# Weights staged apart from the reloaded rows, and the start of the aggregation interleaved with the last attention pairs

## The edit

The raw weights get 1 KB per partition of their own, in a part of the fp8 adjacency buffer that isn't written before step 2's far tiles; the two conversions that write there first now wait for the split. The split into high and low fp16 parts moves from pair 4 to pairs 11 and 13. The reload of x for step 0 no longer waits for the split, and that of step 7 goes to a part of the far buffer. On TensorE, 16 matmuls of the first aggregation group (row tile 2, chunks 0 to 15) go ahead of the last pair's attention products, and the remaining parts of this group are placed in another order between the transposes and products of steps 5 to 7. ScalarE, VectorE and GpSimd take the work of these steps in the matching order.

```diff
--- before.py
+++ after.py
@@ -34,6 +34,8 @@
     RING += [("product", EARLY - 1, 1)]
+    LATE = [("h2", 5), ("product", 5, 0), ("product", 5, 1), ("h2", 6), ("h2", 7),
+            ("product", 6, 0), ("product", 6, 1), ("product", 7, 0), ("product", 7, 1)]
     AT = {item: i for i, item in enumerate(RING)}
@@ -98,6 +100,7 @@
         ones_w = early(6, P)
+        w_in = early(5, 2 * D)
@@ -114,7 +117,7 @@
-        w_in = x_again[:, 0:2 * D]
+        x_last = far[:, 0:ROWS]
         w_hi, w_lo = w_parts[:, 0:2 * D], w_parts[:, 2 * D:4 * D]
@@ -180,17 +183,17 @@
-        def late_bank(i):
-            return 6 + i % 2
+        def late_bank(*item):
+            return 6 + LATE.index(item) % 2
...
-            return 5 + AT["h2", s] % 3 if s < EARLY else late_bank(3 * (s - EARLY))
+            return 5 + AT["h2", s] % 3 if s < EARLY else late_bank("h2", s)
...
-            return 5 + AT["product", s, i] % 3 if s < EARLY else late_bank(3 * (s - EARLY) + 1 + i)
+            return 5 + AT["product", s, i] % 3 if s < EARLY else late_bank("product", s, i)
@@ -259,6 +262,7 @@
         s_xr = sem("x_loaded_again")
+        s_xr_last = sem("last_x_loaded_again")
         s_out = sem("out_stored")
@@ -329,10 +333,12 @@
+                if s == NS - 1:
+                    sp.wait_ge(s_pvt, NT - 1)
+                    sp.dma_start(by_tile(x_last), x_v[:, s * TPS:(s + 1) * TPS, :]).then_inc(s_xr_last, 16)
+                    return
                 if s >= 1:
                     sp.wait_ge(s_evac, 2 * s)
-                else:
-                    sp.wait_ge(s_wsplit, 1)
                 sp.dma_start(by_tile(x_again[:, :]), x_v[:, s * TPS:(s + 1) * TPS, :]).then_inc(s_xr, 16)
@@ -431,6 +437,7 @@
                     pool.wait_ge(s_mean, 1)
+                    pool.wait_ge(s_wsplit, 1)
                 pool.tensor_scalar(far_adj(k, adj_tb), stage[:, 2 * TILE:3 * TILE].rearrange("p (t c) -> p t c", t=TPS),
@@ -482,9 +489,11 @@
                         convert_far(k + LEAD)
-                for done in range(NS - 2):
+                for done in range(NS - 3):
                     if k == FIRST[done + 1] + 3:
                         scales_of_x2(done)
+                if k == FIRST[NS - 1]:
+                    scales_of_x2(5)
             scales_of_x2(6)
@@ -528,6 +537,7 @@
                     act.wait_ge(s_mean, 1)
+                    act.wait_ge(s_wsplit, 1)
                 act.activation(far_adj(k, adj_tb), stage[:, 3 * TILE:4 * TILE].rearrange("p (t c) -> p t c", t=TPS),
@@ -609,15 +619,15 @@
             second_h(5)
+            second_h(6)
             h2_high(5)
-            second_h(6)
             second_high(5, 0)
             second_high(5, 1)
+            second_h(7)
             h2_high(6)
+            h2_high(7)
             second_high(6, 0)
             second_high(6, 1)
-            second_h(7)
-            h2_high(7)
             second_high(7, 0)
@@ -734,10 +744,14 @@
                 then(dve.reciprocal(rden, den_s))
-                dve.wait_ge(s_xr, 16 * (s + 1))
+                if s == NS - 1:
+                    dve.wait_ge(s_xr_last, 16)
+                else:
+                    dve.wait_ge(s_xr, 16 * (s + 1))
+                rows_before = x_last if s == NS - 1 else x_again[:, :]
                 for t in range(TPS):
                     ins = dve.scalar_tensor_tensor(x_row(s * TPS + t), acc(s, t, 0, D), rden[:, t:t + 1],
-                                                   x_again[:, t * D:(t + 1) * D], ALU.mult, ALU.add)
+                                                   rows_before[:, t * D:(t + 1) * D], ALU.mult, ALU.add)
                     if t % 2 == 1:
@@ -800,10 +814,14 @@
-            def split_weights():
+            def weights_high():
                 dve.wait_ge(s_w, 32)
-                then(dve.tensor_scalar(w_hi, w_in, WS, None, ALU.mult))
+                return step_of(dve.tensor_scalar(w_hi, w_in, WS, None, ALU.mult))
+            def weights_low(done):
+                dve.wait_ge(s_step, done)
                 dve.scalar_tensor_tensor(w_lo, w_in, WS, w_hi, ALU.mult, ALU.subtract).then_inc(s_wsplit, 1)
@@ -853,8 +871,10 @@
                         unit_low(k // 2 + 2)
-                    if k == 4:
-                        split_weights()
+                    if k == 11:
+                        split = weights_high()
+                    if k == 13:
+                        weights_low(split)
                     for g in range(EARLY):
@@ -876,10 +896,15 @@
-            for s in range(EARLY, NS):
-                h2_low(s)
-                second_rows(s, 0)
-                second_rows(s, 1)
+            h2_low(5)
+            second_rows(5, 0)
+            second_rows(5, 1)
+            h2_low(6)
+            h2_low(7)
+            second_rows(6, 0)
+            second_rows(6, 1)
+            second_rows(7, 0)
+            second_rows(7, 1)
@@ -964,17 +989,17 @@
-            def late_free(i):
-                pe.wait_ge(s_elo, 2 * NP)
-                pe.wait_ge(s_h2_lo, EARLY)
-                pe.wait_ge(s_tab2, 2 * EARLY)
-                if i >= 2:
-                    before = i - 2
-                    if before % 3 == 0:
-                        pe.wait_ge(s_h2_lo, EARLY + before // 3 + 1)
-                    else:
-                        pe.wait_ge(s_tab2, 2 * EARLY + before // 3 * 2 + before % 3)
+            def late_free(*item):
+                at = LATE.index(item)
+                if at < 2:
+                    pe.wait_ge(s_elo, 2 * NP)
+                    pe.wait_ge(s_h2_lo, EARLY)
+                    pe.wait_ge(s_tab2, 2 * EARLY)
+                elif LATE[at - 2][0] == "h2":
+                    pe.wait_ge(s_h2_lo, LATE[at - 2][1] + 1)
+                else:
+                    pe.wait_ge(s_tab2, 2 * LATE[at - 2][1] + LATE[at - 2][2] + 1)
@@ -982,7 +1007,7 @@
                 else:
-                    late_free(3 * (s - EARLY))
+                    late_free("h2", s)
                 for t in range(TPS):
@@ -992,7 +1017,7 @@
                 else:
-                    late_free(3 * (s - EARLY) + 1 + i)
+                    late_free("product", s, i)
                 if s == 0 and i == 0:
@@ -1064,6 +1089,22 @@
                     last.then_inc(s_hsum, 1)
+            ALL = range(TPS)
+            def aggregate(g, t, b):
+                at = (g * T + b) * ROWS + t * P
+                return pe.matmul(ps[:, agg_bank(g, t), 0:TW], adj_t[:, at:at + P], tab(b), start=(b == 0),
+                                 stop=(b == T - 1))
+            def first_group(tiles, a, b):
+                pe.wait_ge(s_tab2, b // 2)
+                for chunk in range(a, b):
+                    for t in tiles:
+                        last = aggregate(0, t, chunk)
+                return last
@@ -1086,6 +1127,10 @@
                         h2_products(g, after - 1)
+                if k == NP - 1:
+                    pe.wait_ge(s_far, NT)
+                    first_group([2], 0, 16)
                 if PAIR[k][2]:
@@ -1095,46 +1140,26 @@
-            ALL = range(TPS)
+            pe.wait_ge(s_evac, 2 * (NS - 1))
+            first_group([0, 1], 0, 16)
+            h2_transposes(5)
+            first_group([3], 0, 16)
+            h2_products(5, 0)
+            h2_products(5, 1)
+            h2_transposes(6)
+            first_group(ALL, 16, 20)
+            h2_transposes(7)
+            h2_products(6, 0)
+            h2_products(6, 1)
+            first_group(ALL, 20, 24)
+            h2_products(7, 0)
+            h2_products(7, 1)
+            first_group(ALL, 24, 28)
+            first_group(ALL, 28, T).then_inc(s_agg, 1)
+            pe.wait_ge(s_evac, 2 * NS)
             pe.wait_ge(s_adjd, NP)
...
             pe.wait_ge(s_adjt_a, NT // 2)
-            def aggregate(g, t, b):
-                at = (g * T + b) * ROWS + t * P
-                return pe.matmul(ps[:, agg_bank(g, t), 0:TW], adj_t[:, at:at + P], tab(b), start=(b == 0),
-                                 stop=(b == T - 1))
-            def first_group(a, b):
-                for chunk in range(a, b):
-                    if chunk % 2 == 0:
-                        pe.wait_ge(s_tab2, chunk // 2 + 1)
-                    for t in ALL:
-                        last = aggregate(0, t, chunk)
-                return last
-            pe.wait_ge(s_elo, 2 * NP)
-            pe.wait_ge(s_evac, 2 * (NS - 1))
-            pe.wait_ge(s_tab2, 2 * EARLY)
-            first_group(0, 8)
-            h2_transposes(5)
-            first_group(8, 12)
-            h2_products(5, 0)
-            h2_products(5, 1)
-            h2_transposes(6)
-            first_group(12, 16)
-            h2_products(6, 0)
-            h2_products(6, 1)
-            h2_transposes(7)
-            first_group(16, 24)
-            h2_products(7, 0)
-            h2_products(7, 1)
-            first_group(24, T).then_inc(s_agg, 1)
-            pe.wait_ge(s_evac, 2 * NS)
             for g in range(1, NS - 1):
```

## What the kernel has to compute

```python
h = relu(layernorm(x))
n = norm(h, axis=1, keepdims=True)
cos = beta * (h @ h.T) / (n @ n.T + 1e-7)
P = softmax(cos + (1 - adj) * -1e9, axis=1)
x = x + P @ h
h = relu(layernorm(x))
deg = clip(sum(adj, axis=1), 1)
x = x + h @ W_self + (adj @ h / deg) @ W_neigh
```

## Baseline

| what | us |
|---|---|
| time, median of 3 runs | 511.92 (511.32 to 511.96) |
| the profiled execution's own time | 511.28 |
| its span | 509.5 |
| busy: TensorE, VectorE, ScalarE, GpSimd | 470.9, 283.5, 286.1, 287.8 |
| TensorE waits from 375 us on, longest four | 2.0, 1.9, 1.3, 0.7 |

### Its profile

The page is one execution under the profiler, slowest core; times in us unless marked ns, Lnnn a source line. Parts: engine busy times, 40 slices in busy tenths (PEclk is TensorE's granted clock), DMA queues, the critical chain, the costliest instruction groups (busy, mean ns, idle before and its releaser), DMA issues.

```text
span 509.5 us, 12408 instructions
## 1 busy us (share of the span) xinstructions
PE 470.9 (92%) x5200; PEld 394.4 (77%) x5200; DVE 283.5 (56%) x701; ACT 286.1 (56%) x425; POOL 287.8 (56%) x251
## 2 busy tenths in 40 slices
PE   1668969999999999999999999998987899999997
PEld 1636858888888788788888887886776788888886
DVE  6975644666656657656856585675765312222222
ACT  2878845786796677877498769777762200000000
POOL 3889846787797667976589659867762000000000
PEclk9799997999999999999999999999999999999999
DMA  8058274645676536784478357565200000000000
GB/s 250 24 195 284 87 278 162 222 146 200 209 255 244 192 126 225 230 283 154 153 241 276 140 169 242 191 208 170 80 5 22 2 22 22 22 22 23 21 21 22
DMA packets 31548, 74.37 MB, mean 146 GB/s; under 512 B 2560, under 2 KB 15104, under 8 KB 31488
## 3 DMA queue, kind: packets, MB, share of 16 engines
q1 hardware_dynamic: 31488, 73.54, 42.7%
HBM read 71.43 MB, written 2.10 MB: 144 GB/s over the span
## 4 chain that ended last, share of the span: by engine, by line
PE 82%; DVE 7%; DMA 3%; POOL 3%; issue 3%; ACT 2%; SPq 0%; POOLq 0%; DVEq 0%; ACTq 0%
PE ps L1108 22%; PE ps L952 16%; PE ps L963 9%; PE ps L1056 6%; PE ps L1053 6%; PE ps L1055 6%; PE ps L1030 5%; PE ps L1033 5%; PE ps L1032 5%; DMA stage<-in_adj_dram 2%; DVE far L786 1%; DVE adj_t L663 1%; DVE word L776 1%; DVE adj_t L642 1%; ACT word L554 1%
## 5 line engine op out<-in xcount | busy, mean ns | idle before, releaser
L417 POOL TENSOR_TENSOR near<-word,adj_t 128x1024 f32<-128x1024 f32 x72 | 145.1, 2015 | 75.7 <-DVE word L776 73.0
L554 ACT ACTIVATE word<-ps,small 128x512 f16<-128x512 f32 x144 | 135.2, 939 | 79.7 <-PE ps L952 76.7
L776 DVE TENSOR_TENSOR word<-ps,word 128x512 f16<-128x512 f32 x144 | 106.1, 737 | 100.2 <-ACT ps L555 100.2
L952 PE MATMUL ps<-unit_t 128*128 128x512 f16 x432 | 107.9, 381 | 10.2 <-DVE word L776 10.2
L1108 PE MATMUL ps<-table,adj_t 128*128 128x257 f16 x1024 | 114.4, 274 | 0.1
L1108 PEld LDWEIGHTS ps<-table,adj_t 128*128 128x128 fp8e4 x1024 | 99.9, 98 | 13.8 <-issue 0.3
L555 ACT ACTIVATE ps<-ps,small 128x512 f32<-128x512 f32 x144 | 107.0, 743 | 0.0
L1053 PE MATMUL ps<-table,near 128*128 128x129 f16 x576 | 102.8, 219 | 3.0 <-POOL near L417 1.3
L1056 PE MATMUL ps<-table,near 128*128 128x129 f16 x576 | 102.9, 222 | 0.0
L1055 PE MATMUL ps<-table,near 128*128 128x128 f16 x576 | 102.7, 219 | 0.0
L1030 PE MATMUL ps<-table,far 128*128 128x129 f16 x448 | 81.0, 221 | 0.2
(11 more groups left out here) (87 smaller groups left out, 446.5 us busy)
## 6 DMA issues: line engine op xcount, KB each, us to landing
stage<-in_adj_dram SPq DMA_DIRECT2D x128, 512.0 KB, 4.4
x_sb<-in_x_dram SPq DMA_DIRECT2D x4, 512.0 KB, 6.0
x_again<-in_x_dram SPq DMA_DIRECT2D x8, 256.0 KB, 5.4
out_dram<-x_sb SPq DMA_DIRECT2D x7, 256.0 KB, 3.8
out_dram<-x_sb SPq DMA_DIRECT2D x1, 192.0 KB, 2.0
x_again<-in_L_gnn_W_neigh_dram SPq DMA_DIRECT2D x1, 64.0 KB, 5.7
x_again<-in_L_gnn_W_self_dram SPq DMA_DIRECT2D x1, 64.0 KB, 4.1
out_dram<-x_sb SPq DMA_DIRECT2D x1, 64.0 KB, 1.5
```

Source lines behind the costliest of these rows:

```text
L417: pool.tensor_tensor(ring(near, k), ring(word, k), adj_t[:, near_adj(k)], ALU.mult).then_inc(s_near, 1)
L554: act.activation(half(word16, k, c, 0, HIGH, TPS), score(k, c), ACT.Exp, bias=exp_bias, scale=exp_scale)
L776: dve.tensor_tensor(half(word16, k, c, 0, LOW, TPS), score(k, c), half(word16, k, c, 0, HIGH, TPS), ALU.subtract).then_inc(s_elo, 1)
L952: ins = pe.matmul(score(k, c), j, rows, start=i == 0, stop=i == 2)
```

## On the chip

The edit saved 2.2% of the run time.

| | before | after |
|---|---|---|
| time, median of 4 runs | 511.94 us (511.32 to 512.40) | 500.50 us (500.21 to 501.44) |
| ratio | | 0.978, 95% interval 0.9764 to 0.9797 |
| span of the profiled execution | 509.5 us | 498.4 us |
| busy: TensorE, VectorE, ScalarE, GpSimd | 470.9, 283.5, 286.1, 287.8 us | 467.5, 281.6, 286.0, 287.8 us |

The kernel is 11.4 us faster, inside the forecast range (498.5 to 504.5); the forecast value was 501.4. The page's slices after the change: TensorE has no dent and no low clock around 64 to 89 us any more, and the transfers no longer dry up.

What follows compares the result with a forecast made beforehand. TensorE was taken to bound the kernel wherever it is fed; 8.0 us regained early and 2.5 us before the aggregation gave 511.9 - 8.0 - 2.5 = 501.4 us, range 498.5 to 504.5.

Steps and rivals of the forecast that it cites:

- The early hole: TensorE starved between 60 and 90 us because the load queue waits for the weight split; 8.0 us lost, nearly all returning.
- the rival that 3 us of VectorE work delayed the pairs: Pair 4: VectorE's work delayed masks and low halves; with raw weights apart, 509 us or more; no chance stated.
- where VectorE has slack: Pairs 11 and 13, where the weight split moves; no gain of its own was booked.
- The seam: Stretch before the aggregation: waits removed minus a new one, 2.0 + 1.3 - 0.8 = 2.5 us gained.
- The wait for step 7's rows: Before the aggregation: TensorE's 2.0 us wait goes, as the rows are normalised during 16 aggregate matmuls.
- the new one at the second product of step 6: Before the aggregation: a new TensorE wait for the bank of step 7's transposes, costing some 0.8 us.
- The wait at step 5's first product: Before the aggregation: TensorE's 1.9 us wait stays, since VectorE's low part starts after a 2.49 us gap.
- The step that failed inside it: Before the aggregation: aggregate matmuls fill TensorE's wait for the last masked tile, gaining 1.3 us.

## Looking back

### Why the prediction was right, and which of its terms were off

**The early hole: right, and the main cause.** The kernel became 11.4 us faster mainly because the loads of adjacency tiles no longer stand behind the reload of x, which waited for VectorE's split of the weights. The forecast said this, and that 8.0 us would come back. The transfers stopped from 50.8 to 64.6 us before; after the change they run on, and the interval from the first to the tenth far mask is 8.26 us shorter (54.78 against 46.52 us). Of these, 7.49 us come with the raw weights in a place of their own and the wait removed, nothing else being changed (505.56 us against 511.66). With the wait kept and the split moved from pair 4 to pair 2, so that the queue stood for 3.4 us only, the interval was just as short and the kernel took 505.02 us. That settles it against the rival that 3 us of VectorE work delayed the pairs: in pair 2 the work was just as long, and the hole was gone. With the split in pair 5 the kernel took 513.70 us, but only 0.42 us of the added time lies in the early interval, so this run has the right sign and shows little more.

The 8.0 us were counted as matmuls missing from 60 to 90 us against the steady rate, which takes in the slow clock too (0.50 from 78 to 82 us); TensorE's idle time alone is 5.0 us there. That they came within 0.3 us is in part luck: two executions with the same early code differ by 1.1 us in this interval, and the next term was left out.

**A share of it, not foreseen.** The forecast moved the split to a place "where VectorE has slack" and booked nothing for that. It was worth 0.77 us of the 8.26: three profiled executions with the later split have 46.50 to 46.52 us in the early interval, the two that lost the hole with the split still in pair 4 or 2 have 47.29 and 47.28. In pairs 2 and 4 the two instructions take 1.76 and 1.24 us and end just behind the GpSimd operation that runs beside them; in pair 5, with GpSimd idle, they take 0.28 and 0.42 us, and in pairs 11 and 13, where each starts just ahead of the GpSimd operation, 0.28 and 0.41.

**The seam: the waits mostly right, one term mis-sized.** The seam is the stretch between the last far mask and the first row updated from the aggregation. The forecast for it was 2.0 + 1.3 - 0.8 = 2.5 us, and the trace gives 3.11. The wait for step 7's rows (2.0 us) went, and the new one at the second product of step 6 came, 0.76 us where 0.8 was forecast. The wait at step 5's first product was to stay, and it did, 1.75 us for 1.93, behind VectorE's gap of 2.49 us, which is unchanged. That the gap is what holds it is shown: with VectorE's low parts and table rows of the last steps inside the conditional block, the gap was gone there, the wait fell to 0.14 us, and the kernel took 498.72 us.

**The step that failed inside it.** The forecast booked 1.3 us to the 16 aggregate matmuls filling TensorE's wait for the last mask. With these matmuls put behind the last pair the wait of 1.3 us came back, and the time did not change (500.27 us). What counts is how much work stands ahead of step 5's first product, which VectorE's chain releases at its own time: 21.51 us behind the last far mask before the change, 21.47 us after. By then TensorE has done 48 aggregate matmuls before and 64 after. The 16 that are no longer left behind it are worth 1.8 us by their rate in the trace, where the forecast had 1.3. With the waits behind that product, 2.7 us before (0.7 and 2.0) and 1.5 us after (0.7 and 0.8), this makes 3.0 of the 3.11 us. So both the reason and the size of this term were off; the place of the matmuls is worth nothing, their number ahead of that product is.

**The clock in the seam, not foreseen.** The measured gain was 11.4 us, 0.9 more than forecast; the two traces account for 11.1. In three of four profiled executions with the old order of the seam the granted clock fell to 0.50 for most of a stretch of 4 us, and the seam was 1.0 to 1.7 us longer than in the fourth; in none of four with the new order did it fall. Some executions of the kernel before may have lost time in this way that its own trace doesn't show; only one of them was profiled, so this stays open.

**VectorE's gap at the end of the conditional block.** The trace has 2.49 us of "issue" where VectorE leaves the block that holds the attention loop and jumps over a second copy of it. With the work moved ahead of the jump there was no such gap in front of it. A packet of instructions (8 KB) is fetched in the gap, 0.65 us behind the block's last instruction both before and after the change; with the work inside the block none stands there, and one comes 0.28 us behind the new last instruction. The Trainium skill, "Runtime: NRT & Kernel Launch", section "Instruction fetch mechanics", says that a taken branch to a target outside the fetched window must wait until that page is brought in. The traces agree with that. The packet itself took 0.4 us before and 0.5 us after; what fills the rest of the 2.49 us is not shown.

### What to carry to other kernels

One wait in an in-order load queue holds up every load behind it: look at the issue times of the queue, not only at what the engines wait for, and give a transfer that waits for late compute a buffer of its own. Count such a stop from the time at which the next load could have gone out, not from its start. Price a starved stretch by the matmuls missing against the steady rate. Where a consumer is released by another engine's chain, filling a wait ahead of it only moves the idle time on, until the work ahead of it is as long as the chain.

### What the runs showed of the hardware that was not expected

- VectorE's split of 128x256 fp32 took 0.28 us with GpSimd idle and 1.76 us when it started 0.4 us into a GpSimd mask of 2.01 us. It ended 0.15 us behind the mask. The second instruction (0.42 against 1.24 us) did the same with the next GpSimd operation. The Trainium skill, "SBUF — State Buffer", section "SBUF: two separate sides", says that GpSimd and a VectorE instruction in a two-port mode, or one with two SBUF inputs if GpSimd reads SBUF too, lock a shared port pair for a whole instruction, and the later one blocks. These durations agree; that the first instruction, with its one input, ran in a two-port mode is not shown.
- A load queue that stood for 3.4 us cost nothing here: the next tile's buffer was not free before. One that stood for 13.8 us cost 7.5 us; it issued the next tile 10.0 us late.
- In the early hole TensorE came back at a granted clock of 0.50 (the 1.2 GHz level, from 78 to 82 us) after waits of 3.2 and 1.3 us with three matmuls between them, and its eight far-word transposes took 1.91 us instead of 1.04.
